# A recurrent block on one core: two lanes in lockstep, or half a unit apart with keys read first

## The diff under test

The loop of four steps is gone and the eight units are written out in full, so that addresses and semaphore counts are constants. Each part is a function of a unit, and does nothing for a unit that does not exist. In pass u every engine does the first half of unit u (norms, mix, keys, their running maximum and sum, exponents) and the second half of unit u - 1 (weighted sum, third norm, second mix, gate, channel mix, residual) in turn, in nine passes. The matmuls of keys, values and receptance signal one by one, and keys are read and signalled before values; TensorE puts the gate of the other unit between values and receptance. VectorE takes the reciprocal of the gate between the two scans over the keys, and waits for it only ahead of its use. The work of a unit is the same.

```diff
-        def phase_a_vector_steps(dve, step):
-            link = Chain(dve, a_chain, LANES * A_LINKS, step)
-            n = LANES * step + 1
-
-            def tiles(i, t):
-                return x_all[:, bass.ds((LANES * step + i) * UT + t, 1), :].rearrange("p a c -> p (a c)")
-
-            def stats(src, i):
+        UNITS_A = NT // UT
+
+        def here_a(u):
+            return 0 <= u < UNITS_A
+
+        def phase_a_vector(dve):
+            link = Chain(dve, a_chain, 0, 0)
+
+            def tile(u, t):
+                return x_all[:, u * UT + t, :]
+
+            def stats(i, src):
                 for t in range(UT):
                     ins = nc.vector.bn_stats(a_st[i][:, t, :], src(t))
...
+            def gate(u):
+                if not here_a(u):
+                    return
+                i = u % LANES
+                dve.wait_ge(a_er2, u + 1)
+                gate_at[u] = link.put(nc.vector.reciprocal(a_er[i], a_er[i]))
+
+            def channel_sum(u):
+                if not here_a(u):
+                    return
+                i = u % LANES
+                link.wait(gate_at[u])
+                dve.wait_ge(a_cv, u + 1)
                 link(nc.vector.tensor_tensor(flat(a_d[i]), flat(a_er[i]), bK[i][:, :], ALU.mult))
                 nc.vector.tensor_tensor(a_x1t[i], a_x1t[i], a_d[i], ALU.add).then_inc(a_out, 1)
-            for i in range(LANES):
-                dve.wait_ge(a_tr4, n + i)
-                xs = x_all[:, bass.ds((LANES * step + i) * UT, UT), :]
-                nc.vector.tensor_tensor(xs, xs, bT0[i][:, :].rearrange("p (t c) -> p t c", t=UT), ALU.add)\
+
+            def residual(u):
+                if not here_a(u):
+                    return
+                dve.wait_ge(a_tr4, u + 1)
+                xs = x_all[:, u * UT:(u + 1) * UT, :]
+                nc.vector.tensor_tensor(xs, xs, bT0[u % LANES][:, :].rearrange("p (t c) -> p t c", t=UT), ALU.add)\
                     .then_inc(a_x_done, 1)
-            dve.wait_ge(a_x_done, n + 2 * LANES - 1)
-            link.end()
-
-        A_LINKS = 32
-
-        def phase_a_scalar_steps(act, step):
-            n = LANES * step + 1
-            link = Chain(act, a_act_chain, 9 * LANES, step)
-
-            def rstd(i):
+
+            gate_at = {}
+            first_stats(0)
+            for u in range(UNITS_A + 1):
+                weighted_sum(u - 1)
+                first_norm(u)
+                third_stats(u - 1)
+                second_norm(u)
+                third_norm(u - 1)
+                mix(u)
+                second_mix(u - 1)
+                key_maximum(u)
+                gate(u - 1)
+                key_sum(u)
+                exponents(u)
+                first_stats(u + 1)
+                channel_sum(u - 1)
+                residual(u - 1)
+            dve.wait_ge(a_x_done, LANES + UNITS_A)
+
+        def phase_a_scalar(act):
...
+            def read_keys_values(u):
+                if not here_a(u):
+                    return
+                i = u % LANES
+                act.wait_ge(a_kvr, 3 * u + 1)
+                nc.scalar.activation(flat(a_k[i]), bK[i][:, :], ACT.Copy).then_inc(a_kv_ready, 1)
+                act.wait_ge(a_kvr, 3 * u + 2)
                 nc.scalar.activation(flat(a_v[i]), bV[i][:, :], ACT.Copy)
+
+            def read_receptance(u):
+                if not here_a(u):
+                    return
+                i = u % LANES
+                act.wait_ge(a_kvr, 3 * u + 3)
                 nc.scalar.activation(flat(a_er[i]), bT0[i][:, :], ACT.Exp, scale=-1.0).then_inc(a_kv_ready, 1)
-            for i in range(LANES):
-                act.wait_ge(a_ge_in, 2 * (n + i))
+
+            def key_exps(u):
+                if not here_a(u):
+                    return
+                i = u % LANES
+                act.wait_ge(a_ge_in, 2 * (u + 1))
                 nc.scalar.activation(a_g[i], a_g[i], ACT.Exp)
                 nc.scalar.activation(a_ek[i], a_ek[i], ACT.Exp).then_inc(a_ge, 1)
-                act.wait_ge(a_kv_ready, n + i)
+                act.wait_ge(a_kv_ready, 2 * u + 2)
                 nc.scalar.activation(a_er[i], a_er[i], ACT.Identity, bias=1.0).then_inc(a_er_plus, 1)
...
+            rstd(0, a_var1, a_y1)
+            for u in range(UNITS_A + 1):
+                rstd(u, a_var2, a_y2)
+                rstd(u - 1, a_var3, a_y3)
+                read_tokens(u)
+                read_second(u - 1)
+                read_keys_values(u)
+                read_gate(u - 1)
+                read_receptance(u)
+                channel_squares(u - 1, 0, 1)
+                key_exps(u)
+                channel_squares(u - 1, 2, 3)
+                key_log(u)
+                weights(u)
...
+            def mixed(u, *parts):
+                if not here_a(u):
+                    return
+                i = u % LANES
+                pe.wait_ge(a_xxx_ready, u + 1)
+                for j in parts:
+                    nc.tensor.matmul((bK, bV, bT0)[j][i][:, :], wa[:, j * C:(j + 1) * C], flat(a_xxx[i]), start=True, stop=True)\
+                        .then_inc(a_kvr, 1)
+
...
+            def channels(u):
+                if not here_a(u):
+                    return
+                i = u % LANES
+                for c in range(HB):
                     if c >= 2:
-                        pe.wait_ge(a_rk_ready, HB * LANES * step + (c - 2) * LANES + i + 1)
-                    dst = (bV, bT1)[c % 2][i]
-                    nc.tensor.matmul(dst[:, :], wa[:, (4 + c) * C:(5 + c) * C], flat(a_xxx[i]), start=True, stop=True)\
+                        pe.wait_ge(a_rk_ready, HB * u + c - 1)
+                    nc.tensor.matmul((bV, bT1)[c % 2][i][:, :], wa[:, (4 + c) * C:(5 + c) * C], flat(a_xxx[i]), start=True, stop=True)\
                         .then_inc(a_ck, 1)
-            for c in range(HB):
-                for i in range(LANES):
-                    pe.wait_ge(a_rk_ready, HB * LANES * step + c * LANES + i + 1)
+                for c in range(HB):
+                    pe.wait_ge(a_rk_ready, HB * u + c + 1)
                     last = nc.tensor.matmul(bK[i][:, :], wcv[:, c, :], a_rk[i][c], start=(c == 0), stop=(c == HB - 1))
-                    if c == HB - 1:
-                        last.then_inc(a_cv, 1)
-            for i in range(LANES):
-                pe.wait_ge(a_out, n + i)
+                last.then_inc(a_cv, 1)
+
...
+            for u in range(UNITS_A + 1):
+                turn_sum(u - 1)
+                turn_first(u)
+                turn_second(u - 1)
+                mixed(u, 0, 1)
+                gate(u - 1)
+                mixed(u, 2)
+                channels(u - 1)
+                turn_back(u - 1)
...
-            with dve.Fori(0, SA) as step:
-                phase_a_vector_steps(dve, step)
+            phase_a_vector(dve)
```

More of the change, by code:

```diff
@@ L238, in stats, with normalise @@
                 link(ins)
-            def normalise(dst, src, i):
+                return nc.vector.tensor_scalar(a_var[i], a_mv[i][:, :, 1], EPS, None, ALU.add)
+            def normalise(i, dst, src):
                 rsqrt_step(link, a_var[i], a_y[i], a_w[i])
@@ L262, in phase_a_vector_steps, with key_maximum @@
                     .then_inc(a_xxx_ready, 1)
-            for i in range(LANES):
-                dve.wait_ge(a_kv_ready, n + i)
+            def key_maximum(u):
+                if not here_a(u):
+                    return
+                i = u % LANES
+                dve.wait_ge(a_kv_ready, 2 * u + 1)
                 for s in range(2):
@@ L269, in phase_a_vector_steps, with key_sum @@
                 nc.vector.tensor_tensor(a_ek[i], a_k[i], a_m[i][:, :, 1:], ALU.subtract).then_inc(a_ge_in, 1)
-            for i in range(LANES):
-                dve.wait_ge(a_ge, n + i)
+            def key_sum(u):
+                if not here_a(u):
+                    return
+                i = u % LANES
+                dve.wait_ge(a_ge, u + 1)
                 for s in range(2):
@@ L274, in phase_a_vector_steps, with exponents @@
                                                  ALU.mult, ALU.add).then_inc(a_bs_ready, 1)
-            for i in range(LANES):
-                dve.wait_ge(a_bb, n + i)
+            def exponents(u):
+                if not here_a(u):
+                    return
+                i = u % LANES
+                dve.wait_ge(a_bb, u + 1)
                 link(nc.vector.tensor_tensor(a_d[i], a_d[i], a_m[i][:, :, :T], ALU.add))
@@ L282, in phase_a_vector_steps, with weighted_sum @@
                 nc.vector.tensor_scalar(a_e2[i], a_d[i], TF, 0.0, ALU.subtract, ALU.max).then_inc(a_e_in, 1)
-            for i in range(LANES):
-                dve.wait_ge(a_e, n + i)
+            def weighted_sum(u):
+                if not here_a(u):
+                    return
+                i = u % LANES
+                dve.wait_ge(a_e, u + 1)
                 link(nc.vector.tensor_tensor(a_e2b[i], a_e2b[i], a_v[i], ALU.mult))
```

(168 more changed lines are left out.)

46 lines of the change are left out of this document (24 added, 22 removed).

## The computation

```python
def _wkv(u, k, v):                     # scanned over 256 tokens, per sequence and channel
    def step(carry, kv):
        aa, bb = carry
        kk, vv = kv
        p = jnp.maximum(bb, u + kk)
        e1 = jnp.exp(bb - p); e2 = jnp.exp(u + kk - p)
        out = (e1 * aa + e2 * vv) / (e1 + e2)
        p2 = jnp.maximum(bb, kk)
        e1b = jnp.exp(bb - p2); e2b = jnp.exp(kk - p2)
        return ((e1b * aa + e2b * vv, p2 + jnp.log(e1b + e2b)), out)
...
h = _ln(x, ln1_w, ln1_b)               # x comes layer-normed once already, hence two norms in the kernel
xxx = h + (h - x_shifted) * ts
k = xxx @ Wk.T; v = xxx @ Wv.T; r = sigmoid(xxx @ Wr.T)
x = x + r * _wkv(time_first, k, v)
h2 = _ln(x, ln2_w, ln2_b)
xxx2 = h2 + (xx2 - h2) * ts
kc = xxx2 @ Wck.T                      # 128 -> 512 channels: the channel mix
rc = sigmoid(xxx2 @ Wcr.T)
vv = relu(kc) ** 2 @ Wcv.T
return x + rc * vv
```

## Where the time went without the edit

| what | value |
|---|---|
| time, median of 3 | 4386.15 us |
| profiled execution: its time, its span | 4383.15 us, 4381.4 us |
| first stage, first norm to last residual sum | 17.5 to 385.7 us |
| VectorE in the whole span | 3434.9 us busy, 78% |
| TensorE in the whole span | 3982.0 us busy, 91% |
| granted TensorE clock, mean of the span | 0.957 |

### One profiled run, no edit

One profiled execution on the slowest core, in us unless ns is written; L12 is line 12 of the kernel. 1 busy time (PEld: TensorE's weight loads), 2 busy tenths in 40 slices (PEclk: granted clock), 3 DMA queues, 4 the chain that ended last, 5 costly groups with the idle time before them and its releaser, 6 DMA issues.

```text
span 4381.4 us, 119305 instructions
## 1 busy us (share of the span) xinstructions
PE 3982.0 (91%) x47524; PEld 2662.6 (61%) x47524; DVE 3434.9 (78%) x5294; ACT 2610.2 (60%) x5495; POOL 2353.6 (54%) x2019
## 2 busy tenths in 40 slices
PE   3335998999999599999999999999999999999997
PEld 1112444666666467667676677767666767767765
DVE  6775112666666699998999899989999899989996
ACT  2332333666665466676666666676666666666665
POOL 0001000000000488887888788878888778878884
PEclk7667999999999799999999999999999999999999
DMA  3000000000000233332432332333332343332333
GB/s 100 0 0 0 0 0 0 1 1 0 0 0 1 58 92 69 79 76 65 101 76 64 79 95 67 78 71 91 79 79 64 77 101 69 70 79 68 72 79 78
DMA packets 264306, 238.63 MB, mean 54 GB/s; under 512 B 31494, under 2 KB 259979, under 8 KB 263051
## 3 DMA queue, kind: packets, MB, share of 16 engines
q1 hardware_dynamic: 263818, 231.76, 22.7%
HBM read 26.13 MB, written 4.19 MB: 7 GB/s over the span
## 4 chain that ended last, share of the span: by engine, by line
PE 71%; DVE 4%; ACT 4%; issue 2%; SPq 1%; POOL 1%; DMA 1%; DVEq 0%; ACTq 0%; POOLq 0%
PE bank L1583 15%; PE bank L1516 13%; PE bank L1601 8%; PE bank L1556 7%; PE bank L1643 6%; PE bank L1656 2%; PE bank L1549 2%; PE bank L854 2%; PE bank L819 2%; PE bank L843 2%; PE bank L1527 2%; ACT arena L753 2%; PE bank L832 2%; PE bank L824 2%; PE bank L863 1%
## 5 line engine op out<-in xcount | busy, mean ns | idle before, releaser
L1061 DVE TENSOR_TENSOR arena<-bank,tab 128x1024 f32<-128x1024 f32 x768 | 937.0, 1221 | 193.5 <-ACT arena L1286 135.8
L1441 POOL TENSOR_TENSOR arena<-arena 128x512 f32<-128x512 f32 x768 | 1009.9, 1331 | 42.0 <-DMA arena<-arena 40.6
L1583 PE MATMUL bank<-m_vo,arena 128*32 128x512 f32 x6144 | 756.9, 599 | 17.3 <-DVE arena L1154 11.0
L1286 ACT ACTIVATE arena<-bank 128x512 f32<-128x512 f32 x768 | 457.9, 596 | 526.5 <-PE bank L1516 517.7
L1516 PE MATMUL bank<-x_split,wqk_split 128*128 128x256 f32 x4608 | 720.3, 299 | 25.9 <-DVE arena L1061 11.9
L1516 PEld LDWEIGHTS bank<-x_split,wqk_split 128*128 128x128 f32 x4608 | 605.3, 192 | 175.0 <-issue 85.6
L1449 POOL TENSOR_TENSOR arena<-arena 128x256 f32<-128x256 f32 x768 | 556.3, 735 | 170.1 <-ACT arena L1286 169.8
L1310 ACT ACTIVATE arena<-bank 128x512 f32<-128x512 f32 x768 | 457.0, 596 | 186.4 <-PE bank L1583 183.7
L1467 POOL MEMSET arena<- 128x4608 f32 x1 | 3.9, 3947 | 1039.4 <-DVEq L150 1039.4
L1458 POOL TENSOR_TENSOR arena<-arena 128x1024 f32<-128x1024 f32 x192 | 372.1, 1938 | 262.7 <-DVE arena L1109 262.7
L1464 POOL TENSOR_TENSOR arena<-arena 128x1024 f32<-128x1024 f32 x192 | 373.3, 1945 | 127.3 <-DVE arena L1122 127.0
(11 more groups left out here) (236 smaller groups left out, 6991.4 us busy)
## 6 DMA issues: line engine op xcount, KB each, us to landing
arena<-arena SPq DMA_DIRECT2D x1536, 128.0 KB, 2.5
wqk_stage<-in_wqk SPq DMA_DIRECT2D x6, 1024.0 KB, 8.3
out_x<-x_all SPq DMA_DIRECT2D x8, 512.0 KB, 4.9
wvt<-in_wvt SPq DMA_DIRECT2D x6, 512.0 KB, 4.3
wo<-in_wo SPq DMA_DIRECT2D x6, 512.0 KB, 5.4
arena<-in_wbh SPq DMA_DIRECT2D x1, 2048.0 KB, 9.4
arena<-out_x SPq DMA_DIRECT2D x4, 512.0 KB, 6.0
w<-in_w SPq DMA_DIRECT2D x6, 341.0 KB, 5.9
```

Source lines behind the costliest of these rows:

```text
L1061: nc.vector.tensor_tensor(d_t[c % KS].rearrange("p k h t -> p k (h t)"), bank[c % 2][:, :].unsqueeze(1).to_broadcast([P, 2, 2 * T]), tab[: ...
L1286: nc.scalar.activation(d_sq[i % 4].rearrange("p h t -> p (h t)"), bank[c % 2][:, :], ACT.Square).then_inc(s_sq, 1)
L1441: nc.gpsimd.tensor_tensor(d_rot[i // 4][:, i % 4, :, :], t[:, :, 0, :], t[:, :, 1, :], ALU.add).then_inc(s_ad, 1)
L1583: last = nc.tensor.matmul(bank[U_BANK[w]][g * WIN:(g + 1) * WIN, :], d_xt[n % 3][:, w * WIN:(w + 1) * WIN], m_vo[:, 4 * g:4 * g + 4, :].re ...
```

## A guess before measuring

The first stage, 368.2 of 4381.4 us, was taken as bound by VectorE (280.3 us busy). About 4 us from waits, 7 from GpSimd stalls and 2 to 4 from bookkeeping made about 14 us less: 4372 us, range 4357 to 4390.

## Timing with the edit

The kernel needs nearly the same time, 0.25% less.

The changed kernel takes 4373.28 us, the median of eight runs (4369.72 to 4375.6); the kernel before, run beside it, takes 4384.3 us (4378.98 to 4389.12). The ratio is 0.9975 with a 95% interval of 0.9964 to 0.9986: faster by about 11 us. The first stage now runs from 17.5 to 373.2 us, 12.5 us less; what follows takes 3994.7 us where it took 3995.7.

The account below looks back on a forecast made before the run.

Parts of the forecast that it names:

- The channel mix's wait: VectorE in the first stage: the 40.7 us wait, some 10 us a step, goes except for the last unit.
- New waits: VectorE, steady passes: waits for key exponentials 0.7, logarithm 2.1, turn back 1.2, normed tokens 1.4 us; with keys about 6.8 a unit.
- filling and draining: Pipeline's ends, with one unit alone: about 28 us of waits added to 48 us for seven steady passes.
- the logarithm's wait: VectorE waits 2.1 us a unit because ScalarE does two chunks of squares ahead of the logarithm.
- VectorE's own work: First stage: GpSimd's products partly lie beside a wait, an estimated 0.9 us less a unit, 7 us in all.
- The loop's bookkeeping: First stage's loop of steps: writing it out gives 2 to 4 us more.
- Keys first: Keys read first leave VectorE about 1 us of wait a unit instead of 4.4 a step.
- The way to the other side: TensorE stays at its lower clock, ScalarE's chain comes 3 us later in eight units: 10 us lost, 4396 us; slower 0.12.

## Afterwards

### Why the prediction held, and where its terms were off

**The main cause.** The stage became 12.5 us shorter (368.2 to 355.7), and the kernel 11 us faster (ratio 0.9975, 0.9964 to 0.9986). 9.4 of the 12.5 us are VectorE's own busy time, 280.3 to 270.9 us for the same 640 instructions. It is time that VectorE's instructions spent held up beside GpSimd's three products: with these cut to one column, VectorE is busy 257.3 us in the lockstep kernel and 257.9 us in the staggered one. Lockstep stalls it for 23.0 us, the stagger for 13.1. In lockstep the second lane's GpSimd products ran beside the first lane's next two VectorE products (1.57 and 1.64 us instead of 0.69 each); with one unit's products at a time these two keep their speed. And a staggered unit's first products lie beside VectorE's wait of 1.2 us for the turn back and beside a residual sum that reads a bank and isn't slowed. The other 3.1 us are waits.

**The channel mix's wait goes.** The prediction had it vanish except for the last unit. It fell from 40.7 to 4.7 us, one wait.

**New waits take most of it back.** The prediction counted 76 us of waits where 80 were; the trace has 76.1 where 79.1 were. That the total is met so well is in part luck. The terms that it named for a unit add up to 6.4 us and not to the 6.8 it went on with; measured are 7.4 us a unit, 51.7 in the seven steady passes instead of 48, and 24.5 for filling and draining instead of 28. It named the logarithm's wait at 2.1 us in each steady pass, and 2.1 is what it measures, since ScalarE squares two chunks of the other unit first. With these squares moved behind the logarithm and nothing else changed, that wait fell from 15.1 to 5.6 us in all, the stage took 343.6 us and the kernel 4362.65 us (ratio to the kernel before 0.9961, 0.9946 to 0.9976).
**VectorE's own work.** The term for less stall beside GpSimd's products was 7 us, and 9.4 were measured. The direction was right and the size too small, and the picture was only half of it. The prediction had a product lie beside a wait, which is so; that two of VectorE's products would no longer meet the other lane's at all, it did not name. Three of five slowed instructions got their full speed back (one from 984 to 481 ns, one from 1131 to 692, one from 1164 to 692), a fourth went from 1218 to 1136, and the scans got slower (1156 to 1273).

**The loop's bookkeeping: this step failed.** 2 to 4 us were expected from writing the loop out, on top of the waits. Written out with the lanes still in lockstep, the stage took 368.7 us where it was 368.2, with a somewhat lower TensorE clock, and the kernel 4380.83 us against 4381.88 (ratio 0.9997, 0.9988 to 1.0007). What went in it is 1.6 us of gaps between the steps, and these are among the 79.1 us of waits, so the term counted them twice. Outside busy time and waits the stage had 8.8 us before and has 8.7 now: on top of the waits the term is nothing. Together the terms were 14 us, and 12.5 were measured in the stage: the sum came close because a term of 3 us too much and one of 2.4 us too little nearly cancelled.

**Keys first.** The prediction put the keys' wait at about 1 us a unit, and it is 1.2 in the steady passes. With all three matmuls read first the stage took 355.2 us and the kernel 4376.54 us (ratio 0.9983, 0.9973 to 0.9993), so in the total nothing is lost that these runs could tell. But that trace had TensorE at 1.00 for the keys of five units, where the changed kernel had 0.50 to 0.56 behind its first. At the lower level the keys waited 5.6 us a unit instead of 1.2, and three waits behind them were about 2.7 us shorter, because ScalarE worked off its squares meanwhile. Reading keys first is thus worth an estimated 1.3 to 1.7 us a unit at one clock, less than half of what the keys' own wait says. Whether the clock was higher because of that order stays open.

**The way to the other side came in half.** It was a TensorE that stays at its lower level and delays ScalarE's chain by 3 us a unit. The lower level came: matmuls of keys, values and receptance took 935 ns on average instead of 739, and those of keys and values were granted 0.50 to 0.56 in all seven steady passes, where the twelve such matmuls of a step in lockstep had 0.78 in the second to fourth step. The granted clock of the whole stage hides this, 0.67 where it was 0.66. The delay was smaller than feared: in kernels of the same order a pass with these matmuls at the higher level was 2.2 us shorter, and the 1.2 us of the keys' wait at the lower level stood in the sum as 1 us. So this cost lies in the measured time, and with the higher clock in all seven passes the stage would be an estimated 15 us shorter.

**How far the split holds.** With GpSimd's products cut in both kernels the stages were 10.1 us apart (347.1 and 337.0 us), all of it in waits, where 3 to 4 were expected. TensorE's clock accounts for most of the excess: two passes of the staggered one had the higher level, worth 4.4 us, and two steps of the lockstep one a lower mean (0.92 and 0.93 instead of 1.00) during the channel mix, with 1.9 us more of waits. About 4 us remain by this estimate, near the 3.1 us of the uncut kernels. Each was executed once, and no pair of runs had the same clock throughout, so the share of the waits is known to a few us only; the share of the stalls, 9.4 us, doesn't hang on it.

### What to carry to other kernels

When two lanes share engines, a shift by half a unit removes the one long wait and deals out many short ones; count the new ones by each in-order queue before believing in the gain, and set what the bounding engine needs next ahead of the other lane's bulk work. Here one such swap on ScalarE was worth about 10 us, nearly as much as the stagger itself. Read the mean time of the bounding engine's instructions as well as its waits: beside GpSimd's products 23 us of its "busy" time was waiting in disguise. A wait that shrinks, as that for the keys did by 4.4 us a unit, is worth much less if the engine meets the same queue again a few instructions later: here an estimated 1.5 us. And before two traces of a stage are compared to a few us, compare the granted clock of the same matmuls in both, pass by pass: here the difference between its two levels was 2.2 us a pass, and the mean over the stage did not show where it lay.

### What the runs showed of the hardware

**VectorE beside GpSimd.** Products and scans with two inputs in SBUF that began while a GpSimd product ran were slowed (on average over both lanes a scan from 692 to 1156 ns, a product from 685 to 1218), and so was one operation with a single tensor input (481 to 984). A product that had begun 0.32 us ahead of GpSimd's kept its 0.69 us, and so did the residual sum, with one input in a bank. The Trainium skill, page "SBUF — State Buffer", section "Who interferes with whom", states that a VectorE instruction with two SBUF inputs contends with a GpSimd instruction that reads SBUF, that `tensor_scalar` can as well in a mode that uses both ports, and that the loser blocks rather than slows down. The trace before agrees: the single-input operation begun at 144.77 us took 1.49 us instead of 0.48, and ended at 146.26, 0.29 us behind the end of the GpSimd product that had begun at 144.70.

```profile
144.70 1.27 POOL L388 TENSOR_TENSOR arena<-arena 128x512 f32<-128x512 f32 x1 [82.95 <-ACT arena L362]
144.77 1.49 DVE L282 TENSOR_SCALAR arena<-arena 128x512 f32<-128x512 f32 x1
```

**The same matmuls at two clocks.** Not expected was that the higher clock would be granted in some passes and not in others of equal work. The four matmul instructions of keys and values took 3.5 to 3.8 us in the passes of the changed kernel in which the second halves run too. With GpSimd's products cut to one column they took 1.99 us in two of the seven such passes, and with ScalarE's last squares moved behind the logarithm in one of seven. Two passes of the kernel with the cut:

```profile
104.25 3.78 PE L531 MATMUL bank<-arena 128*128 128x512 f32 x4 [1.85 <-DVE arena L278]
...
145.10 1.99 PE L531 MATMUL bank<-arena 128*128 128x512 f32 x4 [1.86 <-DVE arena L278]
```

The granted clock of the same passes, over the matmuls of keys and values and, for the second pass, over the transposes and the idle time ahead:

```profile
104.30:107.80 3.50, 3.50 (x4) 1.47 (x5) 2.19 (x5) 0.60 (x1) 0.00 (x0) 0.50 0.02 5
145.20:146.90 1.70, 1.70 (x4) 0.76 (x5) 1.37 (x4) 0.60 (x1) 0.00 (x0) 1.00 0.00 0
...
139.00:143.00 4.00, 2.74 (x12) 2.28 (x12) 2.93 (x12) 0.80 (x3) 0.00 (x0) 0.50 0.00 0
143.00:145.00 2.00, 0.24 (x2) 0.00 (x0) 1.40 (x3) 1.41 (x3) 0.00 (x0) 0.95 0.00 0
```

In the first pass keys and values ran at 0.50, the lower of the two levels (1.2 GHz), in the second at 1.00, the higher (2.4 GHz). The clock had risen after twelve transposes at 0.50, while TensorE stood all but idle, ahead of the matmuls. In both passes such transposes ended and an idle time of 1.85 or 1.86 us followed. The wait for the keys was 1.20 us in the first and 0.26 in the second, the waits behind it shrank too, and the second pass took 2.2 us less. Why the clock rose early in the one and not in the other stays open.
